# First attention: new slot order, spread softmax of the image tokens, a five-bank opening, and self-attention's first pairs in the last element's slots

## The diff under test

The round b = -1 becomes an `opening()` that spreads the first element's work over banks 0 to 7. Rows of x of element 0 are loaded first. Most of the zero fills go from VectorE to GpSimd, and some only cover the gaps. The slots of the elements are reordered: two of the bank 7 jobs and the image tokens' softmax, formerly one burst of VectorE work in slots 9 and 12, lie in slots 10 to 15. The norms of the image tokens are formed once for all elements. Statistics and normalization for the self-attention's first element move from the last element to the one before it and to its first slots. The last element's slots 9 to 19 carry queries, keys, values and leading scores of the first pairs; the LEAD steps are gone. The end of the last element's first attention goes into the fills of the self-attention loop, up to its second element.

```diff
-        LEAD = 4
...
+            def opening():                                   # TensorE
+                pe.wait_ge(pool_const, POOL_CONSTS)
+                turn_x(0, 0, bank[6])
+                turn_x(0, 1, bank[7])
+                pe.wait_ge(ctx_in, 16)
...
+                need_at(x_done, 2)
+                pe.wait_ge(w0_split, 1)
+                for j in range(NG):
+                    query_lanes(0, j, bank[j if j < 4 else 6])
+                pe.wait_ge(rep_ready, 1)
+                need_at(ctx_ready, 1)
+                pe.wait_ge(const_ready, POOL_FILLS)
+                for j in range(NG):
+                    if j >= 3:
+                        need_at(krep_ready, j - 2)
+                    one = bank[KEY_BANKS[j]]
...
+                prepare(0, bank[5])
+                natural_scores(0, 0)
+                need_at(q0_ready, NG)
+                ip_values(0, bank[6])
+                for i in range(1, RT):
+                    natural_scores(0, i)
+                turn_max0(0, bank[7])
+                pe.wait_ge(rep_ready, 2)
+                scores0(0, 0)
...
             def first_slot(b, u):                            # TensorE
...
-                if now and u in (0, 4, 8, 12):
+                if u in (4, 8):
                     scores0(b, u // 4 + 1)
-                if now:
-                    gram_rows(b, u)
+                gram_rows(b, u)
...
-                if past and u in (14, 15):
-                    turn_heads(b - 1, u - 14, bank[7])
+                if past and u in (12, 16):
+                    turn_heads(b - 1, (12, 16).index(u), bank[7])
...
+                if u == 0:
+                    scores0(b, 1)
+                if u == 12:
+                    scores0(b, NG - 1)
                 if u == 18:
-                    scores0(b + 1, 0)
-                if b == B - 1 and u in (5, 6, 7, 9):
-                    turn_rows(0, (5, 6, 7, 9).index(u), bank[7])
-
-            for b in range(-1, B):
-                for u in range(SLOTS):
-                    first_slot(b, u)
-            for u in range(5):
-                first_slot(B, u)
+                    scores0(c, 0)
+
+                if b == B - 1:
+                    if u in (1, 5, 6, 7):
+                        turn_rows(0, (1, 5, 6, 7).index(u), bank[7])
+                    if u == 9:
+                        pe.wait_ge(weight_split, len(split_jobs))
+                        queries(0)
+                    if u in (10, 11):
+                        value_part(0, 0, u - 10, bank[7])
+                    if u == 14:
+                        queries(1)
+                    if u == 15:
+                        keys(0)
+                    if u == 17:
+                        keys(1)
+                    if u == 18:
+                        value_part(0, 0, 2, bank[2])
+                        value_part(0, 0, 3, bank[3])
+                    if u == 16:
+                        need_at(e0_ready, 2 * NG * B)
+                    if u >= 16:
+                        leading_scores(0, u - 16)
...
+            opening()
+            for b in range(B):
+                for u in range(SLOTS):
+                    first_slot(b, u)
+            emptied7(B - 1, SLOTS - 1)
+            queries(2)
+            leading_scores(1, 0)
+            need_at(v_evac, 4)
+            turn_extra(B - 1, 3, bank[2])
+            sem_squares(B - 1, NG - 1)
+            turn_extra(B - 1, 4, bank[3])
+            leading_scores(1, 1)
+            pe.wait_ge(ones_ready, 1)
+            need_at(q_split, 3)
+            turn_max(0)
...
-            for g in range(-LEAD, G + 4):
+            for g in range(G + 4):
...
             def fill(b, k):                                  # TensorE
                 if b == 0 and k == 0:
+                    turn_squares(B - 1, bank[2])
+                if b == 0 and k == 2:
                     turn_heads(B - 1, 0, bank[2])
+                if b == 1 and k == 2:
                     turn_heads(B - 1, 1, bank[3])
-                if b == 0 and k == 2:
-                    project_first(B - 1, 0, bank[2])
-                    project_first(B - 1, 1, bank[3])
+                if b == 1 and k == 4:
+                    project_first(B - 1, 0, bank[3])
+                if b == 1 and k == 13:
+                    project_first(B - 1, 1, bank[2])
...
             def first_slot(b, u):                            # VectorE
...
-                if past and u == 9:
-                    ip_scores(b - 1)
+                if past and u == 10:
+                    ip_scores(b - 1, 0)
+                if past and u == 11:
+                    ip_scores(b - 1, 1)
+                    ip_scores(b - 1, 2)
...
                 if past and u == 12:
-                    ip_probs(b - 1)
+                    ip_scores(b - 1, 3)
+                if past and u == 13:
+                    ip_scores(b - 1, 4)
...
+                if past and u in (14, 15):
+                    ip_probs(b - 1, 2 * (u - 14))
+                    ip_probs(b - 1, 2 * (u - 14) + 1)
...
-                if b == B - 1 and u == 0:
+                if b == B - 2 and u == 17:
...
                     statistics(0, 0)
                     statistics(0, 1)
```

More of the change, by code:

```diff
@@ L554, in _ @@
             pool.wait_ge(cleared, 2)
-            for b in range(-1, B + 1):
+            for b in range(-1, B):
                 if element(b + 1):
@@ L653, in key_lanes @@
                 nc.scalar.activation(krep[:, :, j * KT:j * KT + NT],
-                                     bank[j][:, 0:B * NT].rearrange("p (b n) -> p b n", b=B), ACT.Copy)\
+                                     bank[KEY_BANKS[j]][:, 0:B * NT].rearrange("p (b n) -> p b n", b=B), ACT.Copy)\
                     .then_inc(krep_hi.up(), 1)
-            def first_slot(b, u):
-                after, now, past = element(b + 1), element(b), element(b - 1)
-                if now and u in (0, 4, 8, 12):
-                    exps0(b, u // 4 + 1, 0)
-                if now:
[L662 to L695, removed]
-                if past and u in (14, 15):
[L697 to L703, removed]
@@ L740, in fill @@
             def fill(b, k):
[L741 to L745, removed]
+                if b == 0 and k == 2:
+                    turned_heads(B - 1, 0, bank[2])
+                if b == 0 and k == 13:
+                    ip_exps(B - 1)
+                if b == 1 and k == 2:
+                    turned_heads(B - 1, 1, bank[3])
                 if element(b) and 7 <= k <= 10:
@@ L974, in ip_probs @@
[L974 to L987 removed]
+                p = ip_p[b]
@@ L1008, in add_first, with vip_columns @@
                                         resid[:, b, 2 * h:2 * h + 2, :], ALU.add).then_inc(o0_added.up(), 1)
+            def vip_columns(c):
+                if c:
+                    need_at(vout_mm, c)
+                for m in range(2):
+                    rows = slice(0, P if m == 0 else TAIL)
+                    last = nc.vector.tensor_tensor(
+                        vipT[rows, m, LANE:].rearrange("p (h n) -> p h n", h=H),
+                        vips[rows, m, c, :].unsqueeze(1).broadcast_to([P if m == 0 else TAIL, H, NIP]),
+                        vip_mask[rows, m, :, :], ALU.mult)
+                last.then_inc(vip_ready.up(), 1)
@@ new lines, in opening @@
+            def opening():
+                for j in range(NG):
+                    lane_rest(qrep(0, j), bank[j if j < 4 else 6], qrep(0, j), q0_hi, j + 1, 0, q0_ready)
+                for j in range(NG):
+                    nc.vector.tensor_copy(row_sel[j], lane_row[:, j:j + 1].broadcast_to([P, P]))\
+                        .then_inc(rep_ready if j == NG - 1 else dve.up(), 1)
+                for j in range(NG):
+                    to = krep[:, :, j * KT:j * KT + NT]
+                    lane_rest(to, bank[KEY_BANKS[j]][:, 0:B * NT].rearrange("p (b n) -> p b n", b=B), to, krep_hi, j + 1, 1,
+                              krep_ready)
+                need_at(prep_mm, 1)
+                need_at(prep_evac, 2)
+                at = C + NT
+                nc.vector.tensor_scalar(ip_n2[:, :], bank[5][:, at:at + B * NIP], EPS_L2 * EPS_L2, None, ALU.max)
+                for m in range(2):
+                    rows = slice(0, P if m == 0 else TAIL)
+                    last = nc.vector.tensor_copy(vips[rows, m, :, :].rearrange("p b n -> p (b n)"),
+                                                 bank[5][rows, at + B * NIP * (m + 1):at + B * NIP * (m + 2)])
+                last.then_inc(ip_taken.up(), 1)
+                need_at(ip_taken, 1)
+                v.wait_ge(const_ready, POOL_FILLS)
+                vip_columns(0)
+                for i in range(RT):
+                    take_natural(0, i)
@@ L1010, in first_slot @@
             def first_slot(b, u):
-                after, now, past = element(b + 1), element(b), element(b - 1)
+                after, past = element(b + 1), element(b - 1)
                 c = b + 1
-                if now:
```

(118 more changed lines are left out.)

560 lines of the change are left out of this document (348 added, 212 removed).

## What the kernel has to compute

```python
# first attention: B, S, C = 4, 512, 160; 20 heads of 8
scores_t = jnp.einsum('bhsd,bhtd->bhst', q, k_t) * attn_scale
probs_t = jax.nn.softmax(scores_t, axis=-1)
text_out = jnp.einsum('bhst,bhtd->bhsd', probs_t, v_t)
attn_scores = jnp.einsum('bhsd,bhnd->bhsn', q, k_ip) * attn_scale
qsem = _l2norm(jnp.einsum('bhst,bte->bhse', probs_t, text_ehs))
sem = jnp.einsum('bhse,bne->bhsn', qsem, _l2norm(ip_ehs))
probs_ip = jax.nn.softmax(attn_scores + SEM_SCALE * sem, axis=-1)   # the image tokens
probs_ip = probs_ip * spatial_mask[None, None, :, None]
out = text_out + jnp.einsum('bhsn,bhnd->bhsd', probs_ip, v_ip)
out = out @ W_out + b_out + residual
# then, per element
n = _layer_norm(x, ln1_g, ln1_b);  x = x + _attention(n, n, ...)        # self-attention
n = _layer_norm(x, ln2_g, ln2_b);  x = x + _attention(n, context, ...)  # cross-attention
x = _geglu_ff(_layer_norm(x, ln3_g, ln3_b), ...) + x
```

## Where the time went without the edit

| | before |
|---|---|
| time, median of 3 runs | 1379.8 us (1373.02 to 1382.14) |
| the profiled execution's own time | 1381.19 us |
| its span | 1379.5 us |
| mean granted TensorE clock | 0.886 |
| TensorE (matmul) busy | 1258.0 us, 91% |
| VectorE busy | 800.1 us, 58% |
| ScalarE busy | 496.4 us, 36% |
| GpSimd busy | 485.6 us, 35% |

### One profiled run, no edit

One profiled execution on the slowest core, in us unless ns is written; L12 is line 12 of the kernel. 1 busy time (PEld: TensorE's weight loads), 2 busy tenths in 40 slices (PEclk: granted clock), 3 DMA queues, 4 the chain that ended last, 5 costly groups with the idle time before them and its releaser, 6 DMA issues.

```text
span 1379.5 us, 19099 instructions
## 1 busy us (share of the span) xinstructions
PE 1258.0 (91%) x7544; PEld 777.2 (56%) x7544; DVE 800.1 (58%) x1547; ACT 496.4 (36%) x723; POOL 485.6 (35%) x278
## 2 busy tenths in 40 slices
PE   4698989878779999999999999999998899999898
PEld 3443444432345556655566556665556576767587
DVE  4244354536256755567556765567522978787484
ACT  1143435233124443334433444334422454443211
POOL 2022524330315465554445444444540342222100
PEclk9565568665669999999999999999999999999799
DMA  5000010100000000000000000000200000000000
GB/s 123 1 19 20 0 39 1 48 1 0 1 0 19 1 20 1 1 1 1 1 1 1 0 1 1 1 1 1 77 1 22 11 20 1 2 1 1 1 10 29
DMA packets 17719, 16.68 MB, mean 12 GB/s; under 512 B 4428, under 2 KB 15072, under 8 KB 17632
## 3 DMA queue, kind: packets, MB, share of 16 engines
q1 hardware_dynamic: 15200, 13.84, 3.7%
q10 hardware_dynamic: 2431, 1.63, 0.4%
HBM read 14.15 MB, written 1.31 MB: 11 GB/s over the span
## 4 chain that ended last, share of the span: by engine, by line
PE 80%; DVE 10%; issue 5%; ACT 2%; POOL 1%; SPq 0%; DMA 0%; POOLq 0%; DVEq 0%; ACTq 0%
PE scores L1634 10%; PE scores L1610 8%; PE scores L1374 7%; PE scores L1323 5%; PE scores L1592 4%; PE scores L1802 3%; PE scores L1667 3%; PE scores L1614 3%; PE scores L1659 3%; PE scores L1324 3%; PE scores L1325 3%; PE scores L1326 3%; PE scores L1885 3%; PE scores L1873 3%; PE scores L1645 2%
## 5 line engine op out<-in xcount | busy, mean ns | idle before, releaser
L1110 DVE TENSOR_REDUCE nmax<-scores 128x2 f32<-128x1024 f32 x160 | 195.3, 1221 | 59.7 <-PE scores L1592 59.7
L627 ACT ACTIVATE attnT<-scores 13x512 f32<-13x512 f32 (+2 forms) x142 | 83.8, 590 | 242.4 <-PE scores L1374 101.7
L737 ACT ACTIVATE prob<-scores 128x1024 f32<-128x1024 f32 x108 | 105.6, 1026 | 166.8 <-PE scores L1614 166.8
L577 POOL TENSOR_TENSOR ksum<-prob 128x1024 f32<-128x1024 f32 x27 | 65.0, 2406 | 233.7 <-PE scores L1645 201.5
L599 POOL TENSOR_TENSOR prob<-prob,inv 128x616 f32<-128x616 f32 x40 | 51.9, 1297 | 192.5 <-DVE inv L1240 192.4
L1634 PE MATMUL scores<-prob,vals 128*64 128x512 f32 x432 | 104.0, 602 | 0.0
L547 POOL TENSOR_TENSOR q_rn<-n2g,minus_half 128x80 f32<-128x80 f32 x4 | 52.6, 13150 | 93.9 <-DVE n2g L953 93.9
L1592 PE MATMUL scores<-k_hi,q_hi 64*128 64x512 f32 x320 | 74.4, 460 | 9.6 <-DVE nmax L1110 4.9
L737 ACT ACTIVATE probT<-scores 128x1024 f32<-128x1024 f32 x52 | 50.8, 1026 | 82.6 <-PE scores L1614 82.6
L925 DVE TENSOR_TENSOR probT<-scores,prob 73x512 f32<-73x512 f32 x54 | 37.0, 685 | 61.3 <-PE scores L1374 60.4
L1610 PE MATMUL scores<-q_hi,k_hi 64*128 64x512 f32 x320 | 64.9, 401 | 6.4 <-issue 6.4
(11 more groups left out here) (303 smaller groups left out, 2813.0 us busy)
## 6 DMA issues: line engine op xcount, KB each, us to landing
resid<-x ACTq DMA_DIRECT2D x4, 320.0 KB, 5.9
w2v<-L_xattn_a_wv SPq DMA_DIRECT2D x1, 1280.0 KB, 6.7
w2k<-L_xattn_a_wk SPq DMA_DIRECT2D x1, 1280.0 KB, 5.6
out<-attnT SPq DMA_DIRECT2D x4, 320.0 KB, 2.5
wo<-L_xattn_a_wo SPq DMA_DIRECT2D x1, 800.0 KB, 4.9
w2o<-L_xattn_a_wo SPq DMA_DIRECT2D x1, 800.0 KB, 7.0
w_room<-L_xattn_a_wq SPq DMA_DIRECT2D x2, 320.0 KB, 3.2
w_room<-L_xattn_a_wq SPq DMA_DIRECT2D x8, 80.0 KB, 3.1
```

The lines of the kernel that those rows point to most:

```text
L577: nc.gpsimd.tensor_tensor(total, a[:, 0:2 * BANK], a[:, 2 * BANK:4 * BANK], ALU.add)\
L627: nc.scalar.activation(out, in_, ACT.Copy, scale=scale).then_inc(done.up(), 1)
L737: nc.scalar.activation(ring[(2 * g + c // 2) % 3][:, half:half + 2 * BANK], two, ACT.Exp)\
L1110: nc.vector.tensor_reduce(nmax[:, g % 2, i, 0:D1 + 1:D1], scores[:, 0:2, :], X, ALU.max, negate=True)\
```

## Timing with the edit

The kernel now needs 6.5% less time.

| | before | after |
|---|---|---|
| time, median | 1378.61 us (1373.02 to 1382.14, 4 runs) | 1287.78 us (1286.62 to 1289.88, 4 runs) |
| ratio, 95% interval | | 0.9346 [0.9311, 0.9381] |
| the profiled execution: its time, its span | 1381.19, 1379.5 us | 1286.62, 1284.9 us |
| mean granted TensorE clock | 0.886 | 0.935 |
| TensorE (matmul) busy | 1258.0 us, 91% | 1207.0 us, 94% |

All of it is gained ahead of the first key scores of the self-attention loop (line 1610 before, 1835 after). They start at 309.8 us instead of 404.9, 95.1 us earlier, and what follows takes 975.1 us after and 974.6 us before.

A forecast was written before the change was run, and what follows sets the result against it. TensorE was taken as the engine everything waits for, neither full nor fast. Gains of 43 - 8 - 9 = 26 us, 12 in the opening and 4 from softmax and slot order summed to 42 us: 1338 us, range 1305 to 1362.

The forecast's parts named there:

- The last element: Last element of the first attention: 57.6 us busy, 17 moved in, 6 of stalls, about 81 us instead of 72.
- Spread softmax and new slot order: In the other elements, the spread softmax and the reordered slots were put at a gain of 4 us.
- Opening: Five banks remove the 8.4 us n_lo wait and much turn-taking; 12 of 16.3 us idle from 20 to 67 us gained.
- The self-attention loop's four early steps: After the first attention, 357 to 400 us: the 43 us stretch leaves the path, 8 us stay behind the last element.
- Moved work that waits on VectorE and stalls the gram rows: In the last element, run in program order: if it grew 45 us and the opening gained nothing, about 1390 us.
- A denser order that lifts the clock, and so a larger gain: In the elements, a denser order might lift the clock; a larger gain, given some of the range, no size.

## Looking back

### Why the prediction was wrong

The direction was right, the size wrong by a factor of two: 42 us forecast, 90.8 us measured, outside the range of 1305 to 1362 us. The main cause of the measured outcome: up to the first key scores of self-attention, TensorE's idle time fell from 84.0 to 35.9 us, which is 48.1 us, and its busy time at half clock from 247.3 to 153.8 us. Half of that difference, another 46.8 us, is the price of the half clock that went, with the same work: counted at full clock it was 197.4 us before and 197.0 after. The forecast priced the first and left the second out of its sum.

- **The failing step: the matmuls were carried over at the durations that they had before, and the clock had no term.** The last element was put at its old busy time of 57.6 us, plus 17 us moved in and 6 us of stalls: 81 us, a loss of 9. It measured 57.0 us, with 53.3 busy, against 67.5 before, a gain of 10.5. (The 57.6 us held the end of the element ahead of it too; its own were 53.8.) The idle time went about as forecast, from 13.8 to 3.7 us. But the moved query and value matmuls lifted the clock at 276.4 us: 11.1 us of more work, counted at full clock, came with 11.6 us less of the clock's price. With the first pairs taken out of the element again, its clock stayed at half for 47.8 us, in which TensorE was busy for 46.8, and it took 56.7 us; with ten unused matmuls alone in their place the clock rose at 276.1 us and the element took 52.8 us.
- **Spread softmax and new slot order, put at 4 us:** the first attention's elements 0 to 2 gained 25.0 us, 17.4 of them by the clock and 6.0 by idle time. The spread is part of it: with the softmax of the image tokens in bursts again, elements 1 and 2 took 7.7 us more in the trace, of the 17.2 us that these two had gained, while the whole kernel took 1291.77 us, 4.0 more, which is not clear of the noise. Which of the other reorderings brought the rest was not run by itself.
- **Opening, put at 12 us of idle time:** it gained 20.7 us, 13.7 of them idle time, 5.8 the clock, which was missing, and 1.2 work. That 13.7 is near 12 is partly luck: the 12 were counted out of the 16.3 us of idle time between 20 and 67 us, and behind 20 us the idle time fell by 6.8 us only. The other 6.9 lie ahead of 20 us, where the removed wait of 8.4 us for n_lo stood (7.1 to 15.5 us). With the opening's five query groups sent through one bank the kernel took 1306.38 us, 18.6 more.
- **The self-attention loop's four early steps, of whose 43 us 8 were to stay:** about right, 35 us forecast and 38.9 measured. They took 47.7 us before, up to the first key scores, and 8.7 after; 12.0 of the 38.9 us are the clock. With these steps put back the kernel took 1318.91 us, 31.1 more.
- **Moved work that waits on VectorE and stalls the gram rows:** named as the way to the other side, and it did not happen: TensorE pauses for 3.7 us in the last element, the moved work included.
- **A denser order that lifts the clock, and so a larger gain:** that was named, and given part of the range instead of a term in the sum. The rows that it needed were there: the clock stood at 0.50 from 320 to 357 us while TensorE was busy for 36.12 of 37 us. Half of that busy time was the price of the half clock, and open to a change that brings other matmuls in.

Eight, eight and five unused matmuls in three gaps of the kernel after made it 15.2 us faster, 1272.6 us, which shows the price of the half clock with no wait removed. What it is in a matmul that lifts the clock stays open.

The Trainium skill, on the page "TensorE: Matmul & The Clock Gate", Part 1, says that "the default state is throttled, and activity releases the throttle". The traces agree at the start of the kernel after, where matmuls of 512 columns go from 0.63 to 0.39 us by 17.0 us. With the first pairs taken out of the last element again they agree less well: there TensorE was busy for 46.8 of 47.8 us, and the clock stayed at half; there the measurement decides.

### What to carry to other kernels

Split TensorE's busy time by the granted clock before pricing a change: idle + work at full clock + half of the busy time at half clock is the length of a stretch, and here the five traces without spare matmuls gave 196 to 198 us of work, for median times from 1288 to 1379 us. A stretch that is busy at half clock can have room for matmuls moved into it: here 11 us of work went into the last element, which took 57.0 us with it and 56.7 without. That holds if the other engines keep up; in the kernel before, with ten spare matmuls in its last element, the clock rose, TensorE waited 2.7 us for VectorE, and the clock was at half again, with no gain in time. Unused matmuls in a gap are a cheap test of what the clock is worth. And compare traces by stage: a difference in a stage that wasn't changed can be chance, as the 3.2 to 3.7 us in element 0 are here.

### What the runs showed of the hardware

- The clock fell after gaps that were small. The longest in the few us ahead of the five falls in the kernel after were of 1.7, 1.0, 2.7, 2.5 and 1.4 us; in the run with ten spare matmuls in the last element they were 0.50 and 0.82 us, close together.
- In the kernel with the first pairs taken out of the last element it stayed at half for 47.8 us in which TensorE paused for 1.0 us in all, while it ran gram rows (73 x 109 weights), squares, transposes and 32-row scores. Over the runs it rose during or right behind query and value columns, the output projection or spare matmuls of 128 x 512, but also during transposes of x, at 126.2 us of the kernel after, and behind them and 32-row scores, at 59.3 and 124.1 us of the kernel just named. Which property of these matmuls counts is left open.
- Identical program parts met the clock at different times: in two runs that share the program up to the last element, the clock rose in element 0 at 59.3 and at 71.3 us, and the element took 60.6 and 64.5 us.
